# Moving the sum over the experts and the residual add of a fused transformer kernel from VectorE to GpSimd

## The chip, the cores and the metric

The kernel runs on one core of a Trainium2 chip. The metric is the device time of one execution in microseconds (us); lower is better. Engines are named as in the profile: PE is TensorE (PEld its weight loads), DVE is VectorE, ACT is ScalarE, POOL is GpSimd, SP is SyncE, which issues most DMAs.

## What is computed

Four sequences (B = 4) of 1056 tokens of width 64. An image goes through a patch DFT and a projection (tok), 32 text tokens are appended, a layer norm, an attention with a relative bias and a second layer norm follow (the "X" half, head width 64), then a causal attention with four rotary heads and a router that picks 2 of 8 experts (the "Y" half). The change lies in the last lines:

```
probs = softmax(flat @ router_w.T)
weights = top-2 of probs, normalised, 0 elsewhere          # [token, 8]
out = 0
for e in range(8):
    hh = silu(flat @ w1[e].T) * (flat @ w3[e].T)           # 170 wide
    out = out + weights[:, e:e+1] * (hh @ w2[e].T)
return x + out                                             # x, with the outer residual: the tile `base`
```

## The kernel before

Tokens are split into nine tiles: eight of 128 and one of 32. The program is five blocks one after the other, each with a list of steps that every engine follows in the same order, and a barrier of all engines at its end: FIRST (weights, tok of sequence 0), START (first attention of sequence 0), FULL (run twice, as a loop), LAST1 and END. FULL, LAST1 and END each hold one expert stage, so there are four in a run, of sequences 0 to 3. With the expert stage of one sequence FULL interleaves two lists of side steps: the end of the X half of the next sequence with its rotary heads (`X_END + HEADS`, among them `ln3a/b/c`, `ystart`, `rope`, `split2`, `stack2`), and tok, layer norm and projections of the one after it (`TOK_HEAD + TOK_TAIL`, among them `ln1a/b/c`). LAST1 has only the first of the two, END neither.

The expert stage. The 8 x 170 hidden rows are 11 chunks c of 128 (the last of 80). Tokens go in three groups t of three tiles (384, 384 and 288 tokens). Step `up(t, c)`: PE multiplies by w1 and w3 (L720, L721, each in a high and a low bf16 part: four matmuls), ACT takes the silu (L927), DVE multiplies (`hid`, L1410). PE may start a step only when DVE has finished the `hid` of two steps before (in group 0 three) (`s_u`), since the two share a pair of banks. From group 1 on PE adds to each step three of the 11 pieces per tile of the product with w2 of the group before (`down_piece`, L738; a piece shows as two records). The last group's pieces follow as the `down` steps at the end.

When the 11 pieces of tile i are in `bank[4 + i % 2]`, DVE runs `gate_tile(i)`: it multiplies the 128x512 bank by the gates (L1397), reduces over the eight experts (L1400) and adds `base` into `res` (L1403). Tiles 0, 1, 2 come in group 1, tiles 3, 4, 5 in group 2, tiles 6, 7, 8 in the `down` steps. SP waits for all nine (`s_res`), then issues the output DMAs, and the block ends.

POOL has little to do in this stage: `ln2b` and `ln3b` (a 128x576 product `hn`, L1033, powers of nine columns, L968, and `xl`, L1051), `rope` (half of the rotation, L1063, behind a memset, L1057), and in FULL `ln1b` (L1033, L968). DVE does the other part of the rotation (L1338) and adds the two (L1342), which waits for POOL's L1063 (`s_rot`); ACT and DVE then split the result (L876, L1232, L1233) for PE's stacking.

`pt`, the ring of 11 slots of 512 columns for the exponentials, is unused in the expert stage.

Of the kernel before, what the change touches and what calls it, by code (L numbers as in the profile page):

```python
# [22 lines left out]
ALU = mybir.AluOpType  # L23
ACT = mybir.ActivationFunctionType
AX = mybir.AxisListType

B, C, TIME, V = 4, 64, 128, 64
# [5 lines left out]
P = 128  # L33
# [7 lines left out]
NE, HID = 8, 170  # L41
ROWS = NE * HID
NC = (ROWS + P - 1) // P
# [13 lines left out]
BIAS_W = NT * P  # L57
BIAS_LEN = BIAS_W + P - 1
PT_RING = 11
CUT = 5  # L60
PARTS = (range(0, CUT), range(CUT, NT))
CHUNK_TILES = 3
# [9 lines left out]
def tokens(i):  # L72

    return P if i < FULL else REST
# [142 lines left out]
class Plan:  # L217
# [5 lines left out]
    def __init__(self, order):  # L223
# [5 lines left out]
        for at, s in enumerate(order):  # L229
# [5 lines left out]
            if kind in ("E1", "E2"):  # L235
                self.exp[s] = nk
                assert nk < PT_RING or nk - PT_RING in self.used, "the ring of exponentials is too short"
                nk += 1
# [24 lines left out]
def program(nc, A, out):  # L263
    ctx = ExitStack()
    with ctx:
        def sb(name, shape, dt=F32):
            return ctx.enter_context(nc.sbuf_tensor(name, shape, dt))
# [3 lines left out]
        def sem(name):  # L271
            s = ctx.enter_context(nc.semaphore(name))
            sems.append(s)
            return s
# [3 lines left out]
        bank = [ctx.enter_context(nc.psum_tensor(f"bank{i}", [P, 512], F32)) for i in range(8)]  # L278
# [39 lines left out]
        h1, xl, x1, base, res = (sb(n, [P, NT, C]) for n in ("h1", "xl", "x1", "base", "res"))  # L318
# [5 lines left out]
        rope = sb("rope", [P, 2, NT, 96])  # L324
# [6 lines left out]
        gate_l, gate_p, gate_e, gate_m, gate_w = (sb(n, [P, NT, NE]) for n in ("gate_l", "gate_p", "gate_e", "gate_m", "gate_w"))  # L331
        gate_s = sb("gate_s", [P, 6, NT])
        silu = sb("silu", [P, 3, CW])
        gated, gsum = sb("gated", [P, NE * C]), sb("gsum", [P, C])
        hid = sb("hid", [P, 2, NC, CW])


# [4 lines left out]
        rec = sb("rec", [P, 4])  # L342
        pt = sb("pt", [P, PT_RING, 512])


        hidf = hid[:, :, :, :].rearrange("p s a b -> p (s a b)")
        w_raw = hidf[0:2 * NFREQ, 0:C * C].rearrange("p (o c) -> p o c", o=C)
        nat = hidf[:, C * C:C * C + NWT * P].rearrange("p (k c) -> p k c", k=NWT)
# [13 lines left out]
        def per_token(ap, n):  # L362

            return ap.unsqueeze(2).to_broadcast([ap.shape[0], ap.shape[1], n])
# [19 lines left out]
        def nat_rows(k):  # L384
# [12 lines left out]
        s_norm_y, s_rstd_y, s_gain_y, s_hi_y, s_hl_y, s_base = (sem(n) for n in (  # L397
            "s_norm_y", "s_rstd_y", "s_gain_y", "s_hi_y", "s_hl_y", "s_base"))
# [4 lines left out]
        s_relb, s_relt, s_relq = (sem(n) for n in ("s_relb", "s_relt", "s_relq"))  # L403
        s_max1, s_mrow1, s_ao1 = (sem(n) for n in ("s_max1", "s_mrow1", "s_ao1"))
        s_max2, s_mrow2, s_ot, s_oT, s_ao2 = (sem(n) for n in ("s_max2", "s_mrow2", "s_ot", "s_oT", "s_ao2"))
        s_logit, s_gexp, s_ab, s_silu, s_u, s_w2, s_res = (sem(n) for n in (
            "s_logit", "s_gexp", "s_ab", "s_silu", "s_u", "s_w2", "s_res"))


        s_out = ctx.enter_context(nc.semaphore("s_out"))  # L410
# [4 lines left out]
        def run_pass(plan, by, b_tok):  # L415
# [13 lines left out]
            with nc.Block() as block:  # L429
# [39 lines left out]
                def _(pe):  # L469
# [154 lines left out]
                    def V1(i, n):  # L624
# [4 lines left out]
                        for jj, j in enumerate(a1_k(i)[n]):  # L629
                            kw = tokens(j)  # L630
                            last = nc.tensor.matmul(bank[5][0:w, 0:C + 1], pt[0:kw, g % PT_RING, w * jj:w * jj + w],  # L631
                                                    v1[0:kw, j, :], start=(j == 0), stop=(j == NT - 1))
# [94 lines left out]
                    def down_piece(t, m):  # L727


                        i, (c, e0, ne, blk) = CHUNK_TILES * t + m // NC, W2B[m % NC]  # L730
                        w, dst, r = tokens(i), bank[4 + i % 2], rows_of(c)
                        if m == 0:
                            pe.wait_ge(s_u, (t + 1) * NC)
                        if c == 0:
                            if i >= 2:
                                pe.wait_ge(s_res, i - 1)
                        q0 = P * (i % CHUNK_TILES)
                        last = nc.tensor.matmul(dst[0:w, C * e0:C * (e0 + ne)], hid[0:r, t % 2, c, q0:q0 + w],  # L738
                                                w2s[0:r, C * blk:C * (blk + ne)], start=(c == 0), stop=(c == NC - 1),
                                                skip_group_check=True)  # L740
                        if c == NC - 1:
                            last.then_inc(s_w2, 1)
# [25 lines left out]
                def _(act):  # L768
# [121 lines left out]
                    def exponents(g, keys, w, scale_):  # L890
                        if g >= PT_RING:
                            act.wait_ge(s_used, plan.used[g - PT_RING])
# [63 lines left out]
                def _(pool):  # L956
# [110 lines left out]
                    def rmsa(_):  # L1067
# [7 lines left out]

                        nc.gpsimd.tensor_tensor(base[:, :, :], h1[:, :, :], x1[:, :, :], ALU.add).then_inc(s_base, 1)

                    steps = {
                        "ln1b": ln1b, "ln2b": ln2b, "ln3b": ln3b, "rope": rope_, "rmsa": rmsa,
                        "proj": proj, "w2blocks": w2_blocks_, "S1": S1, "S2": S2,  # L1080
                    }
                    if is_first:
# [8 lines left out]
                def _(dve):  # L1091
                    count = [0]

                    def link(ins):

                        count[0] += 1
                        ins.then_inc(s_dve, 1)
                        dve.wait_ge(s_dve, count[0])
# [294 lines left out]
                    def gate_tile(i):  # L1393

                        w = tokens(i)
                        dve.wait_ge(s_w2, i + 1)
                        link(nc.vector.tensor_tensor(gated[0:w, :].rearrange("p (e c) -> p e c", c=C),  # L1397
                                                     bank[4 + i % 2][0:w, :].rearrange("p (e c) -> p e c", c=C),
                                                     per_token(gate_w[0:w, i, :], C), ALU.mult))
                        link(nc.vector.tensor_reduce(gsum[0:w, :], gated[0:w, :].rearrange("p (e c) -> p c e", c=C), AX.X, ALU.add))  # L1400
                        if i == 0:
                            dve.wait_ge(s_base, 1)
                        nc.vector.tensor_tensor(res[0:w, i, :], gsum[0:w, :], base[0:w, i, :], ALU.add).then_inc(s_res, 1)  # L1403

                    def up(t, c):
                        n, r, (a, z) = t * NC + c, rows_of(c), chunk_cols(t)
                        dve.wait_ge(s_silu, n + 1)
                        if t == 2 and c == 0:
                            dve.wait_ge(s_w2, CHUNK_TILES)
                        nc.vector.tensor_tensor(hid[0:r, t % 2, c, 0:z - a], bank[2 * pair(n) + 1][0:r, 0:z - a],  # L1410
                                                silu[0:r, n % 3, 0:z - a], ALU.mult).then_inc(s_u, 1)
                        if t == 0 and c in (4, 6, 8, 10):
                            gates(c // 2 - 2)
                        if t >= 1:
                            for m in range(3 * c + 1, 3 * c + 4):
                                if m % NC == 0:
                                    gate_tile(CHUNK_TILES * (t - 1) + m // NC - 1)

                    def down(m):
                        if (m + 1) % NC == 0:  # L1420
                            gate_tile(CHUNK_TILES * 2 + m // NC)
# [90 lines left out]
```

## Time and profile before

| | |
|---|---|
| median of 3 runs | 899.74 us (898.44 to 899.88) |
| the profiled execution: its own time | 900.25 us |
| its span, first to last instruction | 898.5 us |
| PE matmul / weight load busy | 698.5 us (78%) / 506.2 us (56%) |
| DVE busy | 522.1 us (58%), 1244 instructions |
| ACT busy | 347.0 us (39%) |
| POOL busy | 138.3 us (15%), 251 instructions |
| mean granted TensorE clock | 0.872 of full |

Busy time is a share of the whole span; which engine limits a stage has to be read from the waits in that stage. Of a row of the timeline the first number is the start, the second the length (of merged instructions from the first's start to the last's end), and the bracket at the end the time the engine had been idle before it and what ended that.

### The profile page before, as it was taken

Reading aid. Unit: us, or ns where it says so; the run is one execution under the profiler, and the core shown is the slowest. Engines: PE = TensorE matmul, PEld = TensorE weight load, DVE = VectorE, ACT = ScalarE, POOL = GpSimd, SP = SyncE. Lnnn points to the kernel's source line nnn. Section 1 sums busy time; section 2 is a strip of 40 time slices with the busy share of each in tenths; the row PEclk is TensorE's granted clock in tenths of the full one; section 3 lists DMA queues with packets and bytes.
Section 4 is the critical chain, followed back from the end, with each engine's and each line's share of the span. In section 5 each row is a group of like instructions: output and inputs, shape, how many; then the busy total and the mean of one; then the engine's idle time right before and its main releaser. Section 6 shows DMA issues by size and latency. Waiting matters only on the chain. (4 is left out here: it accounts for less than half of the span.)

```text
span 898.5 us, 17730 instructions
## 1 busy us (share of the span) xinstructions
PE 698.5 (78%) x7005; PEld 506.2 (56%) x7021; DVE 522.1 (58%) x1244; ACT 347.0 (39%) x798; POOL 138.3 (15%) x251
## 2 busy tenths in 40 slices
PE   6648984378899877758899877778998787876596
PEld 6326862235677646625667656635777476454276
DVE  0453425555644498756535498765544897753666
ACT  0232222435533335415533335435543451454331
POOL 4120014200102142000102042000113230000100
PEclk9955997559999889959999889969998899798799
DMA  9405000050000000050000000000000000000000
GB/s 172 85 0 96 1 1 1 0 96 2 1 2 1 1 1 1 10 101 1 1 2 1 1 1 1 10 4 2 2 1 2 1 1 13 1 2 1 1 1 13
DMA packets 23853, 14.41 MB, mean 16 GB/s; under 512 B 14426, under 2 KB 23642, under 8 KB 23770
## 3 DMA queue, kind: packets, MB, share of 16 engines
q1 hardware_dynamic: 16426, 10.86, 6.7%
q10 hardware_dynamic: 7344, 2.39, 1.7%
q8 instruction: 59, 0.97, 0.5%
q14 instruction: 24, 0.20, 0.1%
HBM read 12.16 MB, written 1.09 MB: 15 GB/s over the span
## 5 line engine op out<-in xcount | busy, mean ns | idle before, releaser
L1250 DVE TENSOR_REDUCE pmax<-bank 128x1 f32<-128x512 f32 (+14 forms) x288 | 153.0, 538 | 127.7 <-PE bank L648 57.7
L895 ACT ACTIVATE pt<-bank 128x512 f32<-128x512 f32 (+4 forms) x328 | 141.4, 462 | 108.1 <-PE bank L621 31.2
L720 PE MATMUL bank<-ht_m,wt_hi 128*128 128x384 bf16 (+3 forms) x264 | 88.2, 341 | 32.8 <-DVE hid L1410 32.0
L645 PE MATMUL bank<-fk,fq 128*32 128x352 bf16 (+6 forms) x232 | 88.6, 387 | 22.5 <-PEq L1443 10.4
L738 PE MATMUL bank<-w2s,hid 128*128 128x128 f32 (+4 forms) x792 | 105.0, 277 | 0.4 <-DVE hid L1410 0.4
L738 PEld LDWEIGHTS bank<-w2s,hid 128*128 128x128 f32 (+2 forms) x792 | 100.5, 188 | 5.6 <-DVE hid L1410 0.9
L927 ACT ACTIVATE silu<-bank 128x384 f32<-128x384 f32 (+2 forms) x132 | 59.6, 464 | 99.5 <-PE bank L721 98.4
L631 PE MATMUL bank<-v,pt 128*128 128x65 f32 (+3 forms) x648 | 90.1, 284 | 5.8 <-ACT pt L895 5.7
L631 PEld LDWEIGHTS bank<-v,pt 128*128 128x128 f32 (+3 forms) x648 | 80.1, 190 | 15.4 <-issue 5.2
L721 PE MATMUL bank<-ht_m,wt_lo 128*128 128x384 bf16 (+3 forms) x264 | 86.9, 336 | 0.0
L666 PE MATMUL bank<-fqm,fk 128*128 128x128 bf16 (+1 forms) x720 | 69.9, 215 | 21.2 <-ACT pt L895 19.0
L1410 DVE TENSOR_TENSOR hid<-bank,silu 128x384 f32<-128x384 f32 (+2 forms) x132 | 66.0, 519 | 31.6 <-ACT silu L927 30.8
L666 PEld LDWEIGHTS bank<-fqm,fk 128*128 128x128 bf16 x720 | 45.4, 100 | 57.5 <-issue 45.9
L615 PE MATMUL bank<-qt,kt 128*128 128x128 bf16 (+1 forms) x324 | 62.5, 224 | 5.8 <-ACT pt L895 4.1
L1259 DVE CUSTOM_DVE_ANT_0 bank<-bank,relq 128x384 f32<-128x384 f32 (+6 forms) x60 | 33.4, 556 | 56.9 <-PE bank L592 56.8
L616 PE MATMUL bank<-qm,kt 128*128 128x128 bf16 (+1 forms) x324 | 62.2, 223 | 0.0
L720 PEld LDWEIGHTS bank<-ht_m,wt_hi 128*128 128x128 bf16 (+1 forms) x264 | 29.0, 110 | 56.9 <-DVE hid L1410 44.8
L1006 POOL TENSOR_SCALAR fqb<-rmax 128x4 bf16<-128x4 f32 (+1 forms) x36 | 8.7, 241 | 321.6 <-DVE rmax L1279 321.6
L682 PE MATMUL bank<-pt,vf 128*32 128x128 f32 (+2 forms) x1440 | 47.1, 267 | 8.4 <-ACT pt L895 8.0
L645 PEld LDWEIGHTS bank<-fk,fq 128*128 128x128 bf16 (+1 forms) x240 | 25.1, 106 | 42.4 <-issue 24.4
L615 PEld LDWEIGHTS bank<-qt,kt 128*128 128x128 bf16 x324 | 32.6, 101 | 22.8 <-issue 12.0
L682 PEld LDWEIGHTS bank<-pt,vf 128*32 128x32 f32 (+1 forms) x1440 | 33.9, 115 | 15.7 <-issue 13.3
(225 smaller groups left out, 1242.7 us busy)
## 6 DMA issues: line engine op xcount, KB each, us to landing
xs<-in_x SPq DMA_DIRECT2D x8, 1024.0 KB, 10.9
hid<-in_w ACTq DMA_DIRECT2D x4, 320.0 KB
out_dram<-res SPq DMA_DIRECT2D x4, 192.0 KB, 2.3
pt<-bias_ext SPq DMA_DIRECT2D x1, 576.0 KB, 5.7
pt<-in_w ACTq DMA_DIRECT2D x1, 340.0 KB, 12.5
hid<-in_tok_w SPq DMA_DIRECT2D x1, 288.0 KB
out_dram<-res SPq DMA_DIRECT2D x4, 64.0 KB, 1.6
const<-in_const ACTq DMA_DIRECT2D x1, 212.5 KB, 2.9
```

Of the source, the lines that this page charges most:

```text
L615: nc.tensor.matmul(o, kt1[:, P * j:P * j + kw], qt[:, q0:q0 + w], start=True, stop=False)
L616: last = nc.tensor.matmul(o, kt2[:, P * j:P * j + kw], qm[:, q0:q0 + w], start=False, stop=(j > i))
L631: last = nc.tensor.matmul(bank[5][0:w, 0:C + 1], pt[0:kw, g % PT_RING, w * jj:w * jj + w], v1[0:kw, j, :], start=(j == 0), stop=(j == NT - 1))
L645: last = nc.tensor.matmul(dst[0:w, 0:k1 - k0], fq[:, h // 2, q0:q0 + w], fk[:, h % 2, k0:k1], start=True, stop=not diag)
L666: last = nc.tensor.matmul(o, fk[:, h % 2, P * j:P * j + kw], fqm[:, h // 2, q0:q0 + w], start=True, stop=(j < i))
L682: last = nc.tensor.matmul(bank[4][32 * h:32 * h + 32, 0:w], vf[0:kw, j, h % 2, :], pt[0:kw, g % PT_RING, w * jj:w * jj + w], start=(j == 0 ...
L720: nc.tensor.matmul(dst, wt(wt_hi, first + c, r), ht_m[:, a:z], start=True, stop=False)
L721: last = nc.tensor.matmul(dst, wt(wt_lo, first + c, r), ht_m[:, a:z], start=False, stop=True)
L738: last = nc.tensor.matmul(dst[0:w, C * e0:C * (e0 + ne)], hid[0:r, t % 2, c, q0:q0 + w], w2s[0:r, C * blk:C * (blk + ne)], start=(c == 0), ...
L895: nc.scalar.activation(pt[0:kw, g % PT_RING, 0:m * w], bank[2 + g % 2][0:kw, 0:m * w], ACT.Exp, scale=scale_).then_inc(s_exp, 1)
L1250: nc.vector.tensor_reduce(parts[:, n:n + 1], bank[g % 2][0:w, 0:cols[1] - cols[0]], AX.X, ALU.max).then_inc(s_red, 1)
L1410: nc.vector.tensor_tensor(hid[0:r, t % 2, c, 0:z - a], bank[2 * pair(n) + 1][0:r, 0:z - a], silu[0:r, n % 3, 0:z - a], ALU.mult).then_inc( ...
```

## The change

DVE keeps only the multiplication by the gates. It writes its 512 columns to one of three slots of `pt` (`GATED = 3`, slots 0 to 2 in turn) and signals `s_gated`. POOL gets a new function `sum_tile(i)`: it waits for `s_gated`, adds the upper half of the slot onto the lower (256 columns, then 128), adds the last two 64-column parts into `gsum` and signals `s_half`, and adds `base` into `res`. Each of the four additions waits for the one before. DVE waits for `s_half` before it writes a slot again. PE, which waited for `s_res` before it overwrote a bank of tile i - 2, now waits for `s_gated`. The places of the sums in POOL's list are those that `gate_tile` has in DVE's. The tile `gated` of its own is gone.

```
-        gated, gsum = sb("gated", [P, NE * C]), sb("gsum", [P, C])
+        gsum = sb("gsum", [P, C])
...
+        gated = pt[:, 0:GATED, :]
...
                             if i >= 2:
-                                pe.wait_ge(s_res, i - 1)
+                                pe.wait_ge(s_gated, i - 1)
...
+                    def sum_tile(i):
+
+                        w, g = tokens(i), gated[0:tokens(i), i % GATED, :]
+                        pool.wait_ge(s_gated, i + 1)
+                        for n in (NE // 2 * C, NE // 4 * C):
+                            link(nc.gpsimd.tensor_tensor(g[:, 0:n], g[:, 0:n], g[:, n:2 * n], ALU.add))
+                        nc.gpsimd.tensor_tensor(gsum[0:w, :], g[:, 0:C], g[:, C:2 * C], ALU.add).then_inc(s_half, 1)
+                        pool.wait_ge(s_half, i + 1)
+                        nc.gpsimd.tensor_tensor(res[0:w, i, :], gsum[0:w, :], base[0:w, i, :], ALU.add).then_inc(s_res, 1)
+
+                    def up(t, c):
+                        if t >= 1:
+                            for m in range(3 * c + 1, 3 * c + 4):
+                                if m % NC == 0:
+                                    sum_tile(CHUNK_TILES * (t - 1) + m // NC - 1)
+
+                    def down(m):
+                        if (m + 1) % NC == 0:
+                            sum_tile(CHUNK_TILES * 2 + m // NC)
...
                         dve.wait_ge(s_w2, i + 1)
-                        link(nc.vector.tensor_tensor(gated[0:w, :].rearrange("p (e c) -> p e c", c=C),
-                                                     bank[4 + i % 2][0:w, :].rearrange("p (e c) -> p e c", c=C),
-                                                     per_token(gate_w[0:w, i, :], C), ALU.mult))
-                        link(nc.vector.tensor_reduce(gsum[0:w, :], gated[0:w, :].rearrange("p (e c) -> p c e", c=C), AX.X, ALU.add))
-                        if i == 0:
-                            dve.wait_ge(s_base, 1)
-                        nc.vector.tensor_tensor(res[0:w, i, :], gsum[0:w, :], base[0:w, i, :], ALU.add).then_inc(s_res, 1)
+                        if i >= GATED:
+                            dve.wait_ge(s_half, i - GATED + 1)
+                        nc.vector.tensor_tensor(gated[0:w, i % GATED, :].rearrange("p (e c) -> p e c", c=C),
+                                                bank[4 + i % 2][0:w, :].rearrange("p (e c) -> p e c", c=C),
+                                                per_token(gate_w[0:w, i, :], C), ALU.mult).then_inc(s_gated, 1)
```

DVE's list in a FULL block, tile 2 and the rotation behind it. Before (L1397, L1400, L1403 are `gate_tile`, L1338 and L1342 `rope`):

```order
L1110 TENSOR_TENSOR xc<-h,stat_x 128x576 [waits s_dve]
L1410 TENSOR_TENSOR hid<-bank,silu 80x384 [waits s_silu]
L1397 TENSOR_TENSOR gated<-bank,gate_w 128x512 [waits s_w2]
L1400 TENSOR_REDUCE gsum<-gated 128x64 [waits s_dve]
L1403 TENSOR_TENSOR res<-gsum,base 128x64 [waits s_dve]
L1410 TENSOR_TENSOR hid<-bank,silu 128x288 [waits s_w2,s_silu]
L1410 TENSOR_TENSOR hid<-bank,silu 128x288 [waits s_silu]
L1338 TENSOR_TENSOR rope<-qkv_y,const 128x864 [waits s_taken1,s_taken0]
L1342 TENSOR_TENSOR rope<-rope 128x864 [waits s_rot,s_dve]
```

The same place in the changed kernel, whose lines stand 20 to 24 further down:

```order
L1132 TENSOR_TENSOR xc<-h,stat_x 128x576 [waits s_dve]
L1430 TENSOR_TENSOR hid<-bank,silu 80x384 [waits s_silu]
L1421 TENSOR_TENSOR pt<-bank,gate_w 128x512 [waits s_w2]
L1430 TENSOR_TENSOR hid<-bank,silu 128x288 [waits s_w2,s_silu]
L1430 TENSOR_TENSOR hid<-bank,silu 128x288 [waits s_silu]
L1360 TENSOR_TENSOR rope<-qkv_y,const 128x864 [waits s_taken1,s_taken0]
L1364 TENSOR_TENSOR rope<-rope 128x864 [waits s_rot,s_dve]
```

Two instructions a tile are gone from DVE's list, and nothing else moved in it.

POOL's list in a FULL block, from the end of `ln3b` to `ln1b`. Before:

```order
L968 TENSOR_TENSOR stat_x<-stat_x,const 128x9
L1051 TENSOR_TENSOR xl<-xc,stat_x 128x576 [waits s_pool]
L1057 MEMSET fqb 128x36x2 [waits s_taken1,s_taken0]
L1063 TENSOR_TENSOR rope<-qkv_y,const 128x54x8 x2
L1033 TENSOR_TENSOR hn<-xc,par 128x576 [waits s_cent,s_hl_y]
L968 TENSOR_TENSOR stat_x<-stat_x,const 128x9 [waits s_norm_x]
```

In the changed kernel, from the last of the sums of tile 1 on:

```order
L1088 TENSOR_TENSOR res<-gsum,base 128x64 [waits s_half]
L1085 TENSOR_TENSOR pt<-pt 128x256 [waits s_gated]
L1085 TENSOR_TENSOR pt<-pt 128x128 [waits s_pool]
L1086 TENSOR_TENSOR gsum<-pt 128x64 [waits s_pool]
L1088 TENSOR_TENSOR res<-gsum,base 128x64 [waits s_half]
L1059 MEMSET fqb 128x36x2 [waits s_taken1,s_taken0]
L1065 TENSOR_TENSOR rope<-qkv_y,const 128x54x8 x2
L1035 TENSOR_TENSOR hn<-xc,par 128x576 [waits s_cent,s_hl_y]
L970 TENSOR_TENSOR stat_x<-stat_x,const 128x9 [waits s_norm_x]
```

The sums of tiles 0 to 2 stand between `ln3b` and POOL's part of `rope`, those of tiles 3 to 8 behind `ln1b` (in LAST1 behind `rope`).

## Rows read from the trace of the kernel before

**Rows 1.** The page, part 5: PE's w1 products; busy, mean ns, idle before, releaser.
```profile
L720 PE MATMUL bank<-ht_m,wt_hi 128*128 128x384 bf16 (+3 forms) x264 | 88.2, 341 | 32.8 <-DVE hid L1410 32.0
```

**Rows 2.** Stage windows, first FULL: length, busy PE PEld DVE ACT POOL, granted clock, DMA.
```profile
305.00:325.00 20.00, 14.04 (x92) 7.64 (x91) 14.85 (x43) 8.65 (x17) 3.23 (x2) 0.84 0.00 1
...
341.70:357.00 15.30, 12.20 (x109) 10.51 (x108) 14.78 (x26) 6.97 (x18) 6.27 (x5) 1.00 0.00 1
```

**Rows 3.** Groups of DVE by line and form, whole run, columns as in rows 1.
```profile
L1400 DVE TENSOR_REDUCE gsum<-gated 128x64 f32<-128x512 f32 x32 | 33.2, 1038 | 1.1
...
L1397 DVE TENSOR_TENSOR gated<-bank,gate_w 128x512 f32<-128x512 f32 x32 | 21.8, 683 | 3.2 <-PE bank L738 3.0
```

**Rows 4.** Timeline of END, PE, around the gate tile 0 at 860.86.
```profile
860.92 0.83 PE L738 MATMUL bank<-w2s,hid 128*128 128x128 f32 x6
...
862.24 0.83 PE L738 MATMUL bank<-w2s,hid 128*128 128x64 f32 x6
...
864.05 0.83 PE L738 MATMUL bank<-w2s,hid 128*128 128x128 f32 x6
```

**Rows 5.** Timeline of the first FULL, group 1, around gate tile 0.
```profile
332.23 3.55 POOL L968 TENSOR_TENSOR stat_x<-stat_x,const 128x9 f32<-128x9 f32 x2 [2.13 <-DVE stat_x L1328]
...
334.32 0.23 DVE L1403 TENSOR_TENSOR res<-gsum,base 128x64 f32<-128x64 f32 x1
...
333.34 0.83 PE L738 MATMUL bank<-w2s,hid 128*128 128x64 f32 x6
...
335.73 0.83 PE L738 MATMUL bank<-w2s,hid 128*128 128x128 f32 x6
```

**Rows 6.** Groups of POOL by form, whole run: two shapes of one addition.
```profile
L1038 POOL TENSOR_TENSOR h<-h,par 128x512 f32<-128x512 f32 x4 | 5.0, 1256 | 0.0
L1038 POOL TENSOR_TENSOR h<-h,par 32x64 f32<-32x64 f32 x4 | 1.2, 309 | 0.0
```

**Rows 7.** Timeline of END, last tile: DVE's multiplication and its last addition.
```profile
892.50 0.68 DVE L1397 TENSOR_TENSOR gated<-bank,gate_w 32x512 f32<-32x512 f32 x1
...
894.25 0.21 DVE L1403 TENSOR_TENSOR res<-gsum,base 32x64 f32<-32x64 f32 x1
```

**Rows 8.** Timeline of the first FULL, the rotation: ACT, DVE's tile 2, POOL, DVE, PE.
```profile
346.43 0.41 ACT L927 ACTIVATE silu<-bank 128x288 f32<-128x288 f32 x1 [0.75 <-PE bank L721]
...
344.38 0.68 DVE L1397 TENSOR_TENSOR gated<-bank,gate_w 128x512 f32<-128x512 f32 x1
...
345.20 2.16 POOL L1063 TENSOR_TENSOR rope<-qkv_y,const 128x432 f32<-128x432 f32 x2
347.32 2.24 POOL L1033 TENSOR_TENSOR hn<-xc,par 128x576 f32<-128x576 f32 x1
...
347.25 1.05 DVE L1338 TENSOR_TENSOR rope<-qkv_y,const 128x864 f32<-128x864 f32 x1
348.33 2.15 DVE L1342 TENSOR_TENSOR rope<-rope 128x864 f32<-128x864 f32 x1
...
350.90 0.30 PE L720 MATMUL bank<-ht_m,wt_hi 128*128 128x288 bf16 x1 [1.63 <-DVE hid L1410]
```

**Rows 9.** Timeline of START, where the rotation of DVE and POOL begins together.
```profile
158.47 1.06 DVE L1338 TENSOR_TENSOR rope<-qkv_y,const 128x864 f32<-128x864 f32 x1 [1.88 <-ACT qkv_y L870]
...
158.61 2.91 POOL L1063 TENSOR_TENSOR rope<-qkv_y,const 128x432 f32<-128x432 f32 x2
161.48 1.39 POOL L1033 TENSOR_TENSOR hn<-xc,par 128x576 f32<-128x576 f32 x1
161.62 2.17 DVE L1342 TENSOR_TENSOR rope<-rope 128x864 f32<-128x864 f32 x1 [2.09 <-POOL rope L1063]
```

**Rows 10.** Timeline of LAST1, tile 2's last addition and the rotation: DVE, then POOL.
```profile
733.39 1.01 DVE L1403 TENSOR_TENSOR res<-gsum,base 128x64 f32<-128x64 f32 x1
...
736.36 1.06 DVE L1342 TENSOR_TENSOR rope<-rope 128x864 f32<-128x864 f32 x1
...
733.23 2.15 POOL L1063 TENSOR_TENSOR rope<-qkv_y,const 128x432 f32<-128x432 f32 x2
```

More of the change, by code:

```diff
@@ L59 @@
 PT_RING = 11
+GATED = 3
 CUT = 5
@@ L405, in program @@
         s_max2, s_mrow2, s_ot, s_oT, s_ao2 = (sem(n) for n in ("s_max2", "s_mrow2", "s_ot", "s_oT", "s_ao2"))
-        s_logit, s_gexp, s_ab, s_silu, s_u, s_w2, s_res = (sem(n) for n in (
-            "s_logit", "s_gexp", "s_ab", "s_silu", "s_u", "s_w2", "s_res"))
+        s_logit, s_gexp, s_ab, s_silu, s_u, s_w2, s_gated, s_half, s_res = (sem(n) for n in (
+            "s_logit", "s_gexp", "s_ab", "s_silu", "s_u", "s_w2", "s_gated", "s_half", "s_res"))
         s_out = ctx.enter_context(nc.semaphore("s_out"))
@@ L1076, in rmsa @@
                         nc.gpsimd.tensor_tensor(base[:, :, :], h1[:, :, :], x1[:, :, :], ALU.add).then_inc(s_base, 1)
+                    def sum_tile(i):
[14 more added lines that the diff above has]
+                            sum_tile(CHUNK_TILES * 2 + m // NC)
                     steps = {
-                        "ln1b": ln1b, "ln2b": ln2b, "ln3b": ln3b, "rope": rope_, "rmsa": rmsa,
+                        "ln1b": ln1b, "ln2b": ln2b, "ln3b": ln3b, "rope": rope_, "rmsa": rmsa, "up": up, "down": down,
                         "proj": proj, "w2blocks": w2_blocks_, "S1": S1, "S2": S2,
```

## The prediction

> **What bounds the kernel now.** I went first to the page's groups and looked for the engine that PE waits for in the expert stages. PE's w1 products [rows 1] sat idle for 32.0 us in all until DVE's `hid` (L1410) was ready: in these stages DVE's list paces PE. The stage windows of a FULL block [rows 2] say how hard: in 341.7 to 357.0 DVE is busy 14.78 of 15.30 us while PE is not full. So each microsecond that leaves DVE's list there may come off the path. What the change takes away is in the groups by form: a reduction of 1.04 us per tile [rows 3] and an addition of 0.2 us [rows 5, 7]; the multiplication, 0.68 us [rows 3], stays. That is 36 tiles x 1.25 = 45 us of DVE time. How little of it is on the path, and what POOL then holds up, has to be read tile by tile. The path runs through PE's order, so I compare starts of L738 groups, one per step.
>
> **What is gained.**
> END has no side work. A gate tile of 1.95 us delays the next `hid` and PE then loses part of a step. The steps begin at 860.92, 862.24 and 864.05 [rows 4]: 1.32 us for an undisturbed one, 1.81 with the gate tile, a loss of 0.5. With 0.68 us in place of 1.95 nothing is left of it. Five of the nine tiles do this (behind tile 5 come only the `down` steps), so -2.5. Between two banks there is room for no more, so the other 0.75 us of each tile hides.
> FULL and LAST1, tile 0: step starts 333.34 and 335.73 [rows 5], 2.39 us against 1.32, a loss of 1.1. It goes: -1.1 in each of the three blocks. Tile 1 leaves PE without a wait, side products cover it: 0. Tile 2: DVE's next `hid` but one can't begin before ACT's silu, 346.43 + 0.41 = 346.84 [rows 8], which hangs on PE; DVE gets to L1338 at 347.25 today and would not get there earlier: 0. Tile 3 lies where DVE has no idle time: -1.25 in FULL. Tiles 4 to 7 lie where DVE waits for ACT or PE after them: 0.
>
> **What POOL's sums cost.** POOL's addition takes 1.256 us for 512 columns and 0.309 for 64 [rows 6], so 2.1 ns a column over 0.17. The trace has none of 256 or 128 columns in place; by this line they take 0.72 and 0.44, and the two of 64 columns 0.31 each. A hop from POOL's end to a waiting instruction takes 0.1 (158.61 + 2.91 = 161.52, to 161.62) [rows 9]. A sum is 0.72 + 0.44 + 0.31 + 0.31 + 3 x 0.1 = 2.1 us. Its bounds: four times the smallest shape and hops, 1.5; all at the larger shape's 1.256/512 per column plus 0.17 each, 2.3, and 2.6 with the hops at twice.
> The end of a block: from the last multiplication's start to the last addition's end it is 892.50 to 894.46, 1.96 us [rows 7]. Now 0.68 + 0.1 + 2.1 = 2.88: +0.9 in each of the four blocks, since SP's output DMAs and the barrier wait for it. PE hands over tiles 6, 7, 8 slower than 2.1 us each, so POOL has no queue. (At 2.6 us a sum it would, and a block costs +1.9.)
>
> **The rotation, where I think this is decided.** POOL's list puts the sum of tile 2 ahead of its part of `rope`. Today POOL's L1063 runs 345.20 to 347.36 [rows 8], done just as DVE reaches L1338. The multiplication of tile 2 ends at 344.38 + 0.68 = 345.06, so the sum holds POOL to 347.2 (times in this paragraph leave the -1.1 out), and POOL's rotation starts together with DVE's L1338. START shows what follows, in the same code [rows 9]: L1338 begins at 158.47, POOL's pair takes 2.91 instead of 2.16, POOL goes straight on to the product L1033 of `ln1b`, and DVE's L1342, ready 0.14 us later, takes 2.17 instead of 1.06 and ends at 163.79. From L1338's start that is 5.3 us; today's FULL needs 347.25 to 350.48, 3.2 us. So +2.1 in FULL. PE, which waits 1.63 us there already, waits longer by that.
> LAST1 has no L1033 behind: L1063 could start at 733.2 [rows 10], now at 734.6 after the sum; 2.15 us of its own, 1.05 lost to L1338 [rows 8], 0.1 and 1.06 for L1342 give 738.9 against 737.42: +1.5.
> That is one case of something that the trace shows elsewhere too: a DVE instruction with both inputs in SBUF stands still while a POOL addition or product runs. L1403, 0.22 us elsewhere, takes 1.01 under POOL's first L1063 [rows 10]. So the new additions cost something themselves. DVE's `hid` and gate products read one input from PSUM, and END has no other kind: no cost. In FULL and LAST1 the sum of tile 3 lies beside L1232, L1233, L1188, L1208 (both inputs in SBUF). I take one block of the size of L1403's, 1.01 - 0.22 = 0.8 us, with 0 and 1.6 as bounds. In LAST1 tile 3 gives 1.25 and takes 0.8 too.
> The Trainium skill (SBUF — State Buffer, Who interferes with whom) has it that DVE and GpSimd share a pair of ports as an exclusive lock, whichever starts first keeps it "for the whole instruction", and a DVE instruction with two SBUF inputs contends with a GpSimd one that reads SBUF. It speaks against this change, and the trace agrees for products and additions of hundreds of columns [rows 9, 10]. It does not for the power: L1403 took its 0.23 us at 334.32, inside POOL's two L968 (332.23 to 335.78), which read SBUF [rows 5]. What the page's rule would add is rival (d).
>
> **TensorE's clock.** 305 to 325 in FULL, where PE waits for `hid` again and again, has a granted clock of 0.84, 341.7 to 357 has 1.00 [rows 2]: part of the first was run at 1.2 GHz, all of the second at 2.4. The wait behind the rotation grows from 1.63 to about 3.7 us, which may do the same there. Half-speed work costs little while DVE sets the pace: 0 to 1.5 us a block; I take 0.5 in FULL, since DVE is full for nearly all of the second stretch.
>
> **Sum.** FULL: -1.1 (tile 0) + 2.1 (rotation) - 1.25 (tile 3) + 0.8 (standing still) + 0.9 (end) + 0.5 (clock) = +1.95, twice: +3.9. LAST1: -1.1 + 1.5 - 1.25 + 0.8 + 0.9 = +0.85. END: -2.5 + 0.9 = -1.6. Together +3.15, so 903.4 against the profiled execution's own 900.25, which is 0.5 above the median; against the median, 899.74 + 3.15 = 902.9. FIRST and START hold no sum and don't change. The earlier release of PE's banks (`s_gated` for `s_res`) is worth nothing: L738 waits for no one today. The three slots make DVE wait for nothing: the sum of tile i - 3 is over long before tile i.
>
> **Rivals.** 0.2% is 1.8 us, about what can be told from no change.
> (a) Faster: the rotation costs nothing. For it: if DVE's instructions get in between POOL's, the late rotation (POOL's end 347.36 + 2.1 = 349.5) with 1.06 for L1342 ends at 350.6, where it ends now. It decides where L1342 meets L1033 of `ln1b`: if L1342 is first, FULL is -1.1 + 0.1 - 1.25 + 0.9 = -1.35, LAST1, where L1342 starts at 736.85 for 736.36, is -1.1 + 0.5 - 1.25 + 0.9 = -0.95, END -1.6: -5.25, 894.5. Against it: in START L1033 was first by 0.14 us [rows 9]. Chance 0.24.
> (b) No difference: the rotation costs half of what I say in all three blocks, as when L1338 finds POOL not yet begun: 3.15 - 2 x 1.05 - 0.75 = +0.3, so 900.0, with the other terms' errors +- 1.8. Chance 0.18.
> (c) Worse: POOL's additions take the upper bound, 2.6 us. Each of four blocks ends 1.0 later, the rotations 0.5: 3.15 + 4.0 + 1.5 = +8.65, so 908.4. Against it: the line through two shapes [rows 6] would have to be far off. Chance 0.08.
> (d) The power of `ln1b` blocks DVE too. It takes 3.55 / 2 = 1.8 us [rows 5]; between its trigger and L1232 DVE now has two `hid` and a gate product, some 1.3 us, so L1232 would stand for 0.5 us in each FULL: 903.9. L1403 beside the powers [rows 5] speaks against it: chance 0.05. This is the page's lock for the whole instruction, taken at its word.
> My forecast (901.6 to 905) keeps 0.45.
>
> **Range and chances.** Faster: (a) and a little of (b): 0.26. Same: most of (b) and the low edge of the forecast: 0.2. Slower: 0.54. Low 895.5 (into (a)), high 906.5 (into (c)).
>
> **What would show it.** Right: in FULL, POOL's rotation starts where the sum of tile 2 ends and not where `qkv_y` is ready; L1364 (the old L1342) takes about 2.1 us in both FULLs and ends some 5.3 us after L1360 began; PE's wait for `hid` behind it is 3 us or more; in END no PE wait for `hid` is left in groups 1 and 2; from the last gate product to the last addition 2.9 us. Wrong: L1360 and L1364 at 1.05 each, or a sum well off 2.1 us, or DVE at L1360 earlier than today by over a microsecond beside tile 0's, which would mean tile 2's reduction had been on the path.

## The result, and the profile after

The changed kernel takes 900.24 us (median of 20 runs, 897.28 to 904.54), the kernel before 898.15 (20 runs, 896.83 to 899.88): a ratio of 1.0025, 95% interval 1.0016 to 1.0035, some 2.2 us more. The profiled executions don't show it: both took 900.25 us, with a span of 898.5. For the kernel before that is 2.1 us above its median, for the changed kernel it is the median. Outside the four stretches from the gate product of tile 0 to the last addition both kernels have the same lists, and there the profile before adds up to 728.7 us and the one after to 727.4. So the difference has to be read stage by stage.

First the page of the changed kernel, parts 1 and 5 (columns as in [rows 1]). PE's w1 products still wait 31.5 us for DVE's `hid` (32.0 before), although DVE's busy time has fallen by 40.6 us, from 522.1 to 481.5:

```profile
PE 699.5 (78%) x7005; PEld 508.0 (57%) x7021; DVE 481.5 (54%) x1172; ACT 347.2 (39%) x798; POOL 208.8 (23%) x395
...
L722 PE MATMUL bank<-ht_m,wt_hi 128*128 128x384 bf16 (+3 forms) x264 | 89.8, 347 | 32.0 <-DVE hid L1430 31.5
```

POOL's four additions and DVE's multiplication by form, which answer to [rows 3] and [rows 6]:

```profile
L1085 POOL TENSOR_TENSOR pt<-pt 128x256 f32<-128x256 f32 x32 | 24.8, 775 | 81.1 <-DVE pt L1421 81.1
L1085 POOL TENSOR_TENSOR pt<-pt 128x128 f32<-128x128 f32 x32 | 14.9, 464 | 2.5
L1088 POOL TENSOR_TENSOR res<-gsum,base 128x64 f32<-128x64 f32 x32 | 12.1, 379 | 2.5
L1086 POOL TENSOR_TENSOR gsum<-pt 128x64 f32<-128x64 f32 x32 | 11.7, 365 | 2.5
...
L1421 DVE TENSOR_TENSOR pt<-bank,gate_w 128x512 f32<-128x512 f32 x32 | 21.8, 682 | 13.5 <-PE bank L740 9.9 <-POOL gsum L1086 3.5
```

The places of [rows 4] and [rows 7] in END, timeline of the changed kernel: three starts of PE's steps around tile 0, and the last tile. The steps are 1.32 us apart now, with no gap for the gate tile (1.81 before); the end takes 2.77 us, 891.90 to 894.67 (1.96 before):

```profile
862.80 0.83 PE L740 MATMUL bank<-w2s,hid 128*128 128x128 f32 x6
864.12 0.83 PE L740 MATMUL bank<-w2s,hid 128*128 128x64 f32 x6
865.43 0.83 PE L740 MATMUL bank<-w2s,hid 128*128 128x128 f32 x6
...
891.90 0.68 DVE L1421 TENSOR_TENSOR pt<-bank,gate_w 32x512 f32<-32x512 f32 x1 [1.40 <-PE bank L740]
892.66 1.24 POOL L1085 TENSOR_TENSOR pt<-pt 32x256 f32<-32x256 f32 x2
893.98 0.31 POOL L1086 TENSOR_TENSOR gsum<-pt 32x64 f32<-32x64 f32 x1
894.36 0.31 POOL L1088 TENSOR_TENSOR res<-gsum,base 32x64 f32<-32x64 f32 x1
```

The rotation of the first FULL, which answers to [rows 8], and a place behind it. POOL's two L1065 begin at 344.70, where the sum has ended, together with DVE's L1360, and take 3.04 us. POOL goes straight on to L1035 at 347.70, and DVE's L1364, released by the same L1065, begins 0.15 us later and takes 2.17. From L1360's start to L1364's end it is 5.33 us (3.23 before):

```profile
341.83 0.68 DVE L1421 TENSOR_TENSOR pt<-bank,gate_w 128x512 f32<-128x512 f32 x1
342.58 1.26 POOL L1085 TENSOR_TENSOR pt<-pt 128x256 f32<-128x256 f32 x2 [2.48 <-DVE pt L1421]
...
344.33 0.32 POOL L1088 TENSOR_TENSOR res<-gsum,base 128x64 f32<-128x64 f32 x1
344.69 1.05 DVE L1360 TENSOR_TENSOR rope<-qkv_y,const 128x864 f32<-128x864 f32 x1
344.70 3.04 POOL L1065 TENSOR_TENSOR rope<-qkv_y,const 128x432 f32<-128x432 f32 x2
347.70 1.39 POOL L1035 TENSOR_TENSOR hn<-xc,par 128x576 f32<-128x576 f32 x1
347.85 2.17 DVE L1364 TENSOR_TENSOR rope<-rope 128x864 f32<-128x864 f32 x1 [2.10 <-POOL rope L1065]
350.43 0.30 PE L722 MATMUL bank<-ht_m,wt_hi 128*128 128x288 bf16 x1 [3.72 <-DVE hid L1430]
...
352.69 0.75 DVE L1254 TENSOR_TENSOR fqb<-rope,fqb 128x576 bf16<-128x576 f32 x1
353.30 1.36 POOL L1085 TENSOR_TENSOR pt<-pt 128x256 f32<-128x256 f32 x2
353.36 0.99 DVE L1255 TENSOR_TENSOR fkb<-rope,fkb 128x288 bf16<-128x288 f32 x1
```

To compare stages I take each block from the router's maximum (L1360; 299.96, 501.23, 688.76 and 840.79 in the trace before) and list, from there, the starts of the gate products of tiles 0, 2, 3, 4, 5 and the end of the last addition, in us:

| block | kernel | 0 | 2 | 3 | 4 | 5 | end |
|---|---|---|---|---|---|---|---|
| second FULL | before | 32.6 | 44.4 | 52.2 | 59.6 | 67.7 | 81.9 |
| | changed | 32.5 | 43.3 | 53.2 | 59.8 | 67.8 | 82.8 |
| LAST1 | before | 32.6 | 42.8 | 49.3 | 54.8 | 59.8 | 70.1 |
| | changed | 32.6 | 41.8 | 49.4 | 54.9 | 59.9 | 71.0 |
| END | before | 20.1 | 30.2 | 35.2 | 40.3 | 44.3 | 53.7 |
| | changed | 20.7 | 29.8 | 34.5 | 39.1 | 42.5 | 52.7 |

The second FULL gains 1.15 up to tile 2, loses 2.09 from there to tile 3 (the rotation), gains 0.81 to tile 4, and loses 0.8 at its end: +0.91. LAST1: -1.07, +1.18, 0.0, +0.8: +0.92. END from tile 0 on: 33.60 before, 31.94 now: -1.66. With two FULLs that makes +1.1 us (from tile 0 to its end the first FULL takes 50.3 us for 49.3, as the second does). The measured difference is about 1 us more; experiment 9 looks for it, and it stays open.

### The profile page after: what moved, and what is told of

Its sections match the earlier page's. It is cut to its first block and busy times, and to the rows that moved or that the text cites. A ratio compares the mean times of both kernels' runs of the same rounds, so it can differ in the third digit from the quotient of the medians.

```text
span 898.5 us, 17822 instructions
## 1 busy us (share of the span) xinstructions
PE 699.5 (78%) x7005; PEld 508.0 (57%) x7021; DVE 481.5 (54%) x1172; ACT 347.2 (39%) x798; POOL 208.8 (23%) x395
## 3 DMA queue, kind: packets, MB, share of 16 engines
q10 hardware_dynamic: 7344, 2.39, 1.7%
## 5 line engine op out<-in xcount | busy, mean ns | idle before, releaser
L722 PE MATMUL bank<-ht_m,wt_hi 128*128 128x384 bf16 (+3 forms) x264 | 89.8, 347 | 32.0 <-DVE hid L1430 31.5
L929 ACT ACTIVATE silu<-bank 128x384 f32<-128x384 f32 (+2 forms) x132 | 59.6, 464 | 98.6 <-PE bank L723 97.5
L723 PE MATMUL bank<-ht_m,wt_lo 128*128 128x384 bf16 (+3 forms) x264 | 88.8, 343 | 0.0
L1085 POOL TENSOR_TENSOR pt<-pt 128x256 f32<-128x256 f32 (+1 forms) x72 | 44.3, 615 | 87.3 <-DVE pt L1421 84.4
L1008 POOL TENSOR_SCALAR qb<-rmax 128x1 bf16<-128x1 f32 (+1 forms) x36 | 8.0, 221 | 180.7 <-DVE rmax L1287 180.7
```

The lines of the kernel that those rows point to most:

```text
L722: nc.tensor.matmul(dst, wt(wt_hi, first + c, r), ht_m[:, a:z], start=True, stop=False)
L723: last = nc.tensor.matmul(dst, wt(wt_lo, first + c, r), ht_m[:, a:z], start=False, stop=True)
L929: nc.scalar.activation(silu[0:r, n % 3, 0:z - a], bank[2 * pair(n)][0:r, 0:z - a], ACT.Silu).then_inc(s_silu, 1)
```

## The experiments

All ratios are to the kernel before on the same chip, with 95% intervals. A microsecond is 0.0011. Differences to the changed kernel are taken from the two ratios, so each has an uncertainty of about 2 us.

**1. The sum of tile 2 behind POOL's rotation.** Does the +2.1 hang on the sum's place in POOL's list?

```
-                                    sum_tile(CHUNK_TILES * (t - 1) + m // NC - 1)
+                                    i = CHUNK_TILES * (t - 1) + m // NC - 1
+                                    if i == 3:
+                                        sum_tile(2)
+                                    if i != 2:
+                                        sum_tile(i)
```

> POOL's sum of tile 2 is moved behind its rotation (and in FULL behind the power of ln1b), next to the sum of tile 3; nothing else. Rotation theory (the sum ahead of POOL's rotation costs 2.1 us in each FULL and 1.2 in LAST1): POOL's L1065 pair starts where qkv_y is ready, the rotation takes some 3.2 us or less from L1360's start again, PE's wait for hid behind it falls from 3.7 to about 1.6 us, and the time falls by 5.4 us against the changed kernel, to some 3 us below the kernel before (ratio 0.9965), less up to 1 us per block if the two sums together hold DVE's two-SBUF instructions up. Rival (clock theory: the loss against before is the granted clock falling at other moments, not a place in the lists): no change beyond 1 us against the changed kernel, ratio 1.001 to 1.003.

Measured 895.93 us, 0.9968 (0.9952 to 0.9985): 5.1 us less than the changed kernel. Its second FULL, timeline:

```profile
544.40 2.15 POOL L1065 TENSOR_TENSOR rope<-qkv_y,const 128x432 f32<-128x432 f32 x2
546.46 1.05 DVE L1364 TENSOR_TENSOR rope<-qkv_y,const 128x864 f32<-128x864 f32 x1
546.51 2.25 POOL L1035 TENSOR_TENSOR hn<-xc,par 128x576 f32<-128x576 f32 x1
547.54 2.15 DVE L1368 TENSOR_TENSOR rope<-rope 128x864 f32<-128x864 f32 x1
```

POOL's pair is over when DVE's first rotation product begins; from 546.46 to 549.69 it is 3.23 us, as in the kernel before, in both FULLs. In LAST1 it is 2.55 for 3.32, a gain of 0.8 and not the expected 1.2, since the late sum now lies beside DVE's L1368 (1.47 us for 1.06). 2 x 2.1 + 0.8 = 5.0: the rotation's price is shown, place and size.

**2. The last three tiles summed by DVE again**, with a list of the tiles that POOL sums:

```
+            by_pool = list(range(6) if is_last else range(6) if has_tok else range(6))
+            by_dve = [i for i in range(NT) if i not in by_pool]
...
                     def sum_tile(i):
-
+                        if i in by_dve:
+                            return
```

> The sums of tiles 6, 7, 8 are back on DVE, those of tiles 0 to 5 on POOL. End theory: from the last gate product's start to the last addition's end 1.95 us instead of 2.77, so -0.8 in each of four blocks, -3.3 in all against the changed kernel, ratio to the kernel before about 0.999. Rival (SP's DMA issue and the barrier hide the end): each block's last addition is earlier but the next block's first PE instruction is not, and the ratio stays at 1.0025.

Measured 896.58 us, 0.9993 (0.9979 to 1.0008): 2.9 less than changed. END's last tile is DVE's alone, and takes 1.95 us for 2.77; four blocks make 3.3:

```profile
889.44 0.68 DVE L1431 TENSOR_TENSOR pt<-bank,gate_w 32x512 f32<-32x512 f32 x1
890.15 1.00 DVE L1436 TENSOR_REDUCE gsum_d<-pt 32x64 f32<-32x512 f32 x1
891.18 0.21 DVE L1440 TENSOR_TENSOR res<-gsum_d,base 32x64 f32<-32x64 f32 x1
```

**3. POOL sums in END alone**: what the change gives where it collides with nothing.

```
+            by_pool = list(range(NT) if is_last else [] if has_tok else [])
```

> POOL sums only in END; in FULL and LAST1 DVE reduces and adds all nine tiles as in the kernel before (out of the slots of pt). END holds no side work, so by my sum it gains 2.5 us (five PE waits of 0.5) and loses 0.8 at its end: -1.7 against the kernel before, ratio 0.998. Clock theory: no gain to be seen, ratio 1.000 or above.

Measured 895.90 us, 0.9973 (0.9962 to 0.9985), a gain of 2.4 us (1.3 to 3.4). PE's waits for `hid` in END's groups 1 and 2 (858 to 889 us), groups of the kernel before, then of this one:

```profile
L720 PE MATMUL bank<-ht_m,wt_hi 128*128 128x288 bf16 (+3 forms) x40 | 11.8, 306 | 1.6 <-DVE hid L1410 1.6
```

```profile
L730 PE MATMUL bank<-ht_m,wt_hi 128*128 128x288 bf16 (+3 forms) x36 | 10.4, 302 | 0.0
```

END takes 52.2 us for 53.7. So the change itself is worth something, in the one block of four where no one else wants POOL.

**4. Only the collision with `ln1b` taken away.** In the changed kernel POOL's product L1035 begins just before DVE's L1364. Here it waits until that has ended, and all else stays:

```
                         if plan.before("ystart", "ln1b"):
                             pool.wait_ge(s_hl_y, plan.count("ystart", SPLIT_Y))
+                        if has_y:
+                            pool.wait_ge(s_rope, 1)
```

> As the changed kernel, but in FULL POOL's product L1035 of ln1b waits until DVE's L1364 (second part of the rotation) is done. If L1364 stands still because the product holds the port, it takes 1.06 us instead of 2.17, PE's wait behind the rotation falls by 1.1 and the time by 2.2 us in two FULLs (ratio about 1.000); the power of ln1b comes no later, since it waits for DVE's L1225, over 1.3 us behind. If its length had another cause (its operands), it stays at 2.17 and the time at 1.0025.

Measured 898.13 us, 0.9998 (0.9987 to 1.0009): 2.4 less than changed. Second FULL:

```profile
546.81 1.05 DVE L1362 TENSOR_TENSOR rope<-qkv_y,const 128x864 f32<-128x864 f32 x1
546.82 3.03 POOL L1067 TENSOR_TENSOR rope<-qkv_y,const 128x432 f32<-128x432 f32 x2
549.96 1.06 DVE L1366 TENSOR_TENSOR rope<-rope 128x864 f32<-128x864 f32 x1 [2.10 <-POOL rope L1067]
551.15 1.41 POOL L1037 TENSOR_TENSOR hn<-xc,par 128x576 f32<-128x576 f32 x1 [1.30 <-issue]
```

L1366 takes 1.06 us where it took 2.17, the rotation 4.21 for 5.33, in both FULLs: 2.2 us. This collision is not part of the rotation's +2.1, as the kernel before has it too: there L1342 takes 2.15 us beside L1033 [rows 8]. The +2.1 lies in front of L1364, in the 2.10 us that it waits for POOL's pair, which starts late and which DVE's L1360 also stretches by 0.9. So the wait added here is an improvement of its own and not the change's cost taken back. The Trainium skill (SBUF — State Buffer, Who interferes with whom) has the port pair go to whichever engine starts first; in the changed kernel POOL was first by 0.15 us. My reading, which no run separates, is that its next instruction stood ready in its queue while DVE's had to be released by a semaphore.

**5. The cost without the gain.** The kernel before, with DVE doing all its sums, and a dummy sum of four additions on an idle slot ahead of POOL's rotation, its result thrown away:

```
+                        if i == 2:
+                            g = pt[:, GATED, :]
+                            pool.wait_ge(s_gated, i + 1)
+                            for n in (NE // 2 * C, NE // 4 * C):
+                                link(nc.gpsimd.tensor_tensor(g[:, 0:n], g[:, 0:n], g[:, n:2 * n], ALU.add))
+                            link(nc.gpsimd.tensor_tensor(gsum[:, :], g[:, 0:C], g[:, C:2 * C], ALU.add))
+                            link(nc.gpsimd.tensor_tensor(gsum[:, :], gsum[:, :], base[:, i, :], ALU.add))
```

> The kernel before in all but one thing: DVE multiplies, reduces and adds all nine tiles, and POOL, ahead of its rotation, runs four additions of the shapes of a sum (256, 128, 64, 64 columns) on an idle slot of pt once tile 2 is multiplied; their result is thrown away. This is the rotation's cost alone. Rotation theory: L1364 ends 5.3 us after L1360 begins in both FULLs, +2.1 each, and +1.2 in LAST1, END +0: +5.4 in all, ratio 1.006. Rival (the sum ahead of the rotation costs only with DVE's lists shortened): ratio 1.000 to 1.002.

Measured 903.05 us, 1.0068 (1.0042 to 1.0093), so +6.1. Second FULL:

```profile
547.23 1.05 DVE L1377 TENSOR_TENSOR rope<-qkv_y,const 128x864 f32<-128x864 f32 x1
547.37 2.91 POOL L1073 TENSOR_TENSOR rope<-qkv_y,const 128x432 f32<-128x432 f32 x2
550.25 1.39 POOL L1043 TENSOR_TENSOR hn<-xc,par 128x576 f32<-128x576 f32 x1
550.38 2.17 DVE L1381 TENSOR_TENSOR rope<-rope 128x864 f32<-128x864 f32 x1 [2.11 <-POOL rope L1073]
552.97 0.30 PE L730 MATMUL bank<-ht_m,wt_hi 128*128 128x288 bf16 x1 [3.69 <-DVE hid L1454]
```

The same row pattern as in the changed kernel, from POOL's side alone: 5.32 us, and from tile 0 to tile 3 each FULL takes 2.1 us more than before, LAST1 1.3: together 5.5.

**6. Repairs added up.** First the changes of experiments 1 and 2 together:

> The sum of tile 2 behind POOL's rotation and tiles 6, 7, 8 summed on DVE, together. If the two costs are separate, the gains add: -4.3 and -2.9 us against the changed kernel as measured one by one, ratio to the kernel before 0.9935. If both only shift the moments at which the clock falls, they don't add, and the ratio stays at 0.997.

Measured 893.49 us, 0.9946 (0.9925 to 0.9966). With the wait of experiment 4 besides:

> As the run before it, and in FULL POOL's product of ln1b waits for DVE's L1364. Late sum of tile 2 leaves L1364 at 2.14 us, held up by that product, so 1.1 us in each FULL should go: ratio 0.991. If PE's wait on ACT behind the rotation (0.6 us in the changed kernel) takes the rest up, it is 0.993.

Measured 889.15 us, 0.9901 (0.9879 to 0.9923). With that wait in START too (`if plan.before("rope", "ln1b")` for `if has_y`), where the collision was there before the change [rows 9]:

> As the run before it, with that wait in START too, where L1364 takes 2.17 us in every kernel so far. If START's rotation is on the path, 1.1 us more goes (ratio lower by 0.001); if the other side steps of START cover it, nothing changes.

Measured 887.70 us, 0.9887 (0.9868 to 0.9905). Second FULL:

```profile
541.46 2.15 POOL L1075 TENSOR_TENSOR rope<-qkv_y,const 128x432 f32<-128x432 f32 x2
...
543.51 1.05 DVE L1376 TENSOR_TENSOR rope<-qkv_y,const 128x864 f32<-128x864 f32 x1
544.59 1.06 DVE L1380 TENSOR_TENSOR rope<-rope 128x864 f32<-128x864 f32 x1
545.78 1.41 POOL L1045 TENSOR_TENSOR hn<-xc,par 128x576 f32<-128x576 f32 x1 [2.18 <-issue]
546.08 0.30 PE L730 MATMUL bank<-ht_m,wt_hi 128*128 128x288 bf16 x1 [0.54 <-DVE hid L1453]
```

The rotation is down to 2.14 us, below the kernel before's 3.23. START's own share (its L1342 fell from 2.17 to 1.06 in the trace) is not resolved by the times: the intervals of the last two overlap.

**7. The wait without POOL's sums.** All sums on DVE, as before the change, with the waits in FULL and START.

```
+            by_pool = list([] if is_last else [] if has_tok else [])
```

> All nine sums on DVE as in the kernel before; the one difference is that POOL's product of ln1b waits for DVE's L1364, in START and FULL. It tells how much of the gain of the last combined kernel needs POOL's sums at all. L1364 should take 1.06 us in START and FULL instead of 2.15: -1.1 us three times, ratio 0.9965, against 0.9887 with the sums of tiles 0 to 5 on POOL. If the wait alone gives 0.990 or less, the sums on POOL are worth nothing.

Measured 898.24 us (893.05 to 901.61), 0.9999 (0.9982 to 1.0017): a miss. The rotation did what was expected of it (2.15 us, and tile 3 to 0.8 nearer to tile 2 in both FULLs), but from tile 4 to tile 5 it takes 9.24 and 9.13 us for 8.05, with a stretch of low clock there that the trace before has not (experiment 9). From tile 0 to the end the FULLs are thus 0.4 and 0.3 longer, and with START's 1.1 these stretches hold a gain of 0.4 only. But the profiled execution took 895.90 us, 4.35 less than that of the kernel before, and the rest of this lies where the lists are the same. So where the median lost the 3 us that were expected is not shown.

**8. Few sums on POOL.** Tiles 0 and 3 in FULL and LAST1, 0 to 4 in END, with the waits: the tiles for which the prediction claimed a gain. Tile 2's sum is DVE's, so nothing stands ahead of POOL's rotation.

```
+            by_pool = list(range(5) if is_last else [0, 3] if has_tok else [0, 3])
```

> POOL sums only those tiles whose removal from DVE's list gained by my working: 0 and 3 in FULL and LAST1, 0 to 4 in END; DVE sums the rest; POOL's product of ln1b waits as in the last combined kernel, and no sum stands ahead of POOL's rotation but that of tile 0. If tiles 1, 2, 4, 5 are worth nothing, the ratio is that of the combined kernel, 0.9887 within 0.002. If they are worth their 1.25 us in part, it is 0.992 or more.

Measured 887.54 us, 0.9888 (0.9871 to 0.9906), the same as with six tiles. The traces say it more closely: from tile 0 to the end the FULLs take 46.68 and 46.67 us, and 46.66 and 46.65 in the kernel of experiment 6 that has six tiles and the wait in FULL. So taking tiles 1, 2, 4 and 5 off DVE is worth nothing in FULL, and in LAST1 0.3 us (37.18 for 36.89). From tile 0 to the end it has, against before, -2.65 in each FULL, -0.4 in LAST1, -2.5 in END, and -1.1 in START's rotation: -9.3, for -10 by the ratio. This and the kernel with six tiles beat both kernels by over 1%.

**9. The changed kernel profiled twice more.** The blocks' sum left 1 us open. The profiled executions of experiments 1, 4, 7 and of the first and the last kernel of 6 had a longer way from tile 4 to tile 5 in one FULL or both (9.1 to 9.7 us):

> The changed kernel as it is, a second look. Its runs spread from 897.3 to 904.5 us, those before from 896.8 to 899.9. Clock theory for the spread: block by block everything up to the gate product of tile 4 repeats within 0.1 us of the first look once the moments of a lower clock are allowed for; from tile 4 to tile 5 of a FULL, where PE sets the pace, it is 8.05 us at full clock and 9.1 to 9.7 if a stretch at 1.2 GHz falls there; the execution's time is higher by that. Rival: some block is longer at the same granted clock (a wait that comes and goes).

> The same kernel, a third look. Clock theory: tile 4 to tile 5 of each FULL is 8.05 us, or 9.1 to 9.7 where a stretch at 1.2 GHz falls in it; no other difference to the first two looks.

They took 902.19 and 900.79 us (897.03 for the kernel before beside them), and both have it in the second FULL: 9.69 and 9.68 us from tile 4 to tile 5. Stage windows (columns as in [rows 2]) of the execution of 900.79 us, tiles 3 to 4 and 4 to 5; then of the changed kernel's first profile; then of experiment 1, tiles 3 to 4; then of the kernel before, tiles 4 to 5:

```profile
553.10:560.04 6.94, 5.85 (x47) 5.17 (x47) 5.99 (x11) 4.96 (x13) 4.74 (x5) 0.84 0.00 0
560.04:569.73 9.69, 8.63 (x67) 6.93 (x66) 4.37 (x11) 3.14 (x7) 1.83 (x4) 0.82 0.01 2
```

```profile
553.90:560.50 6.60, 5.83 (x46) 5.15 (x46) 5.83 (x12) 4.60 (x12) 4.36 (x5) 0.81 0.00 0
560.50:568.50 8.00, 6.93 (x67) 5.49 (x65) 4.32 (x10) 3.10 (x7) 1.83 (x4) 1.00 0.01 2
```

```profile
551.40:558.00 6.60, 4.54 (x42) 3.90 (x42) 5.83 (x12) 4.46 (x12) 6.21 (x8) 1.00 0.00 0
```

```profile
560.90:569.00 8.10, 7.03 (x68) 5.59 (x67) 5.68 (x13) 3.11 (x8) 0.00 (x0) 1.00 0.01 2
```

Between tiles 4 and 5 PE is busy 87 to 89% of the window, and a granted clock of 0.82, part of the stretch at 1.2 GHz and the rest at 2.4, makes it 1.6 us longer. Between tiles 3 and 4 the same lower level costs little: 6.6 us in the first profile and 6.9 in the later one with such a stretch (a fall), 6.59 in experiment 1 without one.

The second expectation missed a difference: both executions also take 6.41 us from tile 3 to 4 of LAST1, with a fall there, where the first profile takes 5.47. And the falls don't account for the whole times. From tile 0 to the end the four blocks add up to 171.0, 174.2 and 174.0 us in the changed kernel's three profiles (169.8 before), a rise of 1.2, 4.4 and 4.2; the rest, where the lists are as before, adds up to 727.4, 726.2 and 725.0 (728.7 before). What a fall costs at one place can be gained at another: the first FULL of the first profile lacks the one that the trace before has from 324.6 on, and reaches tile 0 0.8 us earlier. So the 1 us stays open.

## Why the prediction came out as it did

The direction held, and so did the mechanism that decides it, the rotation behind the sum of tile 2. The size did not: forecast +3.15 from 899.74, measured +2.1 to +2.25 over a kernel before whose median is 898.15. Of the 2.7 us between 902.9 and 900.24, 1.6 is that base, a median of three runs that lay above that of twenty, and about 1 is the sum.

What failed in the sum is the FULL block: +1.95 forecast, +0.91 measured, twice. Two of its terms were mis-sized. The clock's +0.5 behind the rotation came to 0 in the first profile, and tile 3 with the standing still came to -0.8 and not -0.45. LAST1 came out near its forecast (+0.92 for +0.85) by luck, as two misses cancel there: the rotation 0.3 too high, tile 3 0.45 too low. END is right (-1.66 for -1.6). The blocks thus give +1.1 for +3.15, and the 1 us between them and the measured time is in none of the terms. By its steps:

- **What bounds the kernel.** DVE paces PE in these stages, and PE's wait for `hid` is nearly what it was (31.5 us for 32.0). Off DVE came 40.6 us of busy time and not 45.
- **END, -2.5.** Measured -2.47 up to tile 5; the step with the gate tile is as long as the others.
- **FULL and LAST1, tile 0, -1.1.** PE's steps around it went from 2.39 to 1.31 us apart, and tile 2 comes 1.15 and 1.07 earlier. Tiles 1, 2 and 4 to 7 at nothing: right, by L1360's start (1.14 earlier in the second FULL, so tile 0's gain alone) and by experiment 8, but for 0.3 us in LAST1.
- **A sum, 2.1 us and +0.9 at each end.** Measured 2.0 in END with its hops, and +0.81; experiment 2 took it back. In the blocks the additions average 0.775, 0.464, 0.365 and 0.379 us, more than 0.72, 0.44, 0.31, 0.31, since some are stretched beside DVE's products. (The bound of 2.3 adds up to 2.24 and that of 2.6 to 2.54; nothing hangs on it.)
- **The rotation, +2.1 in FULL.** Right to 0.1 us: 5.33 for 5.3, PE waits 3.72 for about 3.7. Experiments 1 and 5 show it from two sides. Its LAST1 term, +1.5, was too large: 1.18. POOL's pair started at 733.36, where 734.6 - 1.1 = 733.5 was forecast, and lost 0.8 us to L1360 (2.96 for 2.15) and not 1.05.
- **Tile 3, -1.25 and +0.8.** Mis-sized. It came to -0.8 in FULL, since only one DVE product stood still on the path: L1255, 0.99 us for 0.45. POOL's last two additions were stretched instead (0.82 and 0.71 us), which no one waits for. In LAST1 it came to 0 and not -0.45: there PE and not DVE paces tiles 3 to 4 (before the change PE is busy 5.04 of 5.40 us in 738.1 to 743.5, DVE 4.50), which the prediction had not separated.
- **The clock, +0.5 in FULL.** Too high where I put it. All three profiled executions of the changed kernel have a fall behind the rotation in both FULLs, the profile before in neither, but DVE sets the pace there and it costs 0 to 0.3 us. The longer wait need not be its cause either: experiment 3, with DVE's old list in FULL, has a fall at the same place. A cost that the prediction lacks is that of a fall between tiles 4 and 5, where PE is the pace: 1.6 us. Two of the changed kernel's three profiles have that once, the profile before has not. Whether this makes up the missing 1 us of the median is not shown, and what decides where a fall comes stays open.
- **The rivals.** (a) fell with L1035 ahead of L1364, by 0.15 us as in START. It was also priced too low: experiment 4 turns that order round and the rotation still takes 4.21 us, not the 3.35 that (a) needs (347.25 to 350.6), since DVE's first product stretches POOL's pair by 0.9. (b) fell too: the rotation cost all of it in FULL. (c): the sums took 2.0. (d): the product L1254, with both inputs in SBUF, took its usual 0.75 us from 352.69, nearly all of it inside POOL's power L970 (351.53 to 353.33). So the power of nine columns held it up as little as L1403 [rows 5]. The lock for the whole instruction, which the Trainium skill (SBUF — State Buffer, Who interferes with whom) states for DVE's two-port modes and which the prediction took for all, shows here beside POOL's products and additions (L1255 took 0.99 us for 0.45 beside the one of 256 columns).

The result is decided by the order in one queue: that one sum ahead of POOL's rotation costs 5 us over three blocks, more than the rest of the change brings (without it, experiment 1 is 2.9 us below the kernel before).

## What to carry to other kernels

Price work moved to an idle engine at what stands behind it in that engine's queue, and not at its own length: here 2 us of sum held up a rotation that DVE and then PE waited for, and placing it behind that rotation turned a loss of 0.25% into a gain. When two engines share a port, look at which of their instructions are released by the same event; here the one already at the head of its own queue went first, by 0.13 to 0.15 us, and a wait that costs nothing let the critical one ahead (1.1 us each time). And read the gain of removed work stage by stage from the other engines' starts: of nine tiles, two in FULL and five in END paid, and moving only those was as good as moving six.

## What was not expected of the hardware

A stretch at 1.2 GHz costs little where DVE sets the pace (6.6 to 6.9 us from tile 3 to 4 with one, 6.59 without) and 1.1 to 1.6 us where PE does (9.1 to 9.7 for 8.0). In LAST1, where PE paces tiles 3 to 4 as well, it costs 0.95 (6.42 in experiment 4 for 5.47, with a granted clock of 0.73 in 736.0 to 742.4). That may be part of why the runs of the changed kernel spread more, 7.3 us from the lowest to the highest for 3.1 before. The mean granted clock of a run does not tell it: 903.56 us had 0.872, 897.82 us 0.868.

The standing still goes both ways: while DVE's product of 864 columns ran, POOL's pair took 2.9 to 3.0 us for 2.15, and POOL's additions of 64 columns, 0.31 us alone, took 0.7 to 0.8 between DVE's products.
